# Two feed-forward layers around a state-space mixer on one core: earlier mixer steps, shared table loads, time steps beside z, segment sums in fp32r

## The chip, the cores and the metric

The kernel runs on one core of a Trainium2 chip. The metric is the device time in microseconds (us) of one execution. All times here are in us unless ns is written. The engines are named as the profile names them: PE is TensorE (PEld its weight loads), DVE is VectorE, ACT is ScalarE, POOL is GpSimd, SP is SyncE, which here only issues DMAs.

## The reference, cut to what matters

The input is x, 8 sequences of 512 tokens with 128 features. The layer is a feed-forward half step (side 0), a state-space mixer, and the feed-forward half step again (side 1), each after a layer norm and each added to x.

```
def ffn(x):                                   # 64 routed experts, top 8, and 2 shared ones
    probs = softmax(x @ router_w + router_b)
    tw, ti = top_k(probs, 8); tw = tw / sum(tw)
    routed = sum_e cw[e] * (silu(x @ w1[e] + b1[e]) @ w2[e] + b2[e])    # H = 32 each
    shared = sum_s silu(x @ sw1[s] + sb1[s]) @ sw2[s] + sb2[s]          # H = 256 each
    return routed + shared

def attn(u):
    z, xBC, dt = split(u @ W_in.T)            # 256, 512 and 4 columns
    x, B, C = split(silu(causal_conv4(xBC)))  # 4 heads of 64, and 128 and 128
    dt = softplus(dt + dt_bias)
    state = state * exp(dt * A) + dt * B x    # scan over the tokens
    y = state C + D * x
    return rmsnorm(y * silu(z)) @ W_out.T

x = x + 0.5 * ffn(norm(x));  x = x + attn(norm(x));  x = x + 0.5 * ffn(norm(x))
```

## The kernel before, in words

**Runs, blocks and slots.** One side of one sequence is a run; there are 16 runs, in the order of the list `RUNS`, so run 5 is side 1 of sequence 0. A run has 20 blocks of 128 hidden rows: 4 shared ones, then 16 that hold four routed experts each. A block is one slot, numbered n from 0 to 319, and run r starts at slot 20r. In slot n PE does `up` of block n (L349 to L351, three fp32r matmuls of 512 columns into one of three `up_ps` banks), then whatever steps are due, then `down` of block n-3 (L363, one fp32 matmul of 512 columns, which the profile shows as two instructions). ACT applies the silu to the bank (L513). For a routed block DVE multiplies it by the gate rows (L645), `gated`. Up n waits until block n-3 has been through that. The gate rows come by DMA: the router's weights are written to DRAM (`rows_out`, L282) and read back, spread over 32 partitions, with four DMAs for a block (L291), through a ring of four buffers.

**Routers.** Each run has a router, whose steps sit at slots counted from the start of the run (the table `RT`): statistics of x and the normalised `r_xn` on DVE (L669), its transposes on PE (L331), copies on ACT, logits on PE (L380), logits and peak on DVE, an exp on ACT (L526) between two loads of function tables (L524 and L531), top 8 and the rest on DVE (L685 to L694), `cwq` on POOL, its transposes on PE, and `weights`. All of them are due before the run starts, between slots -17 and -3. After the run ACT takes out the sum (`ffn_y`, L541), PE transposes it and DVE adds it to x.

**Mixers.** The mixer of sequence b hangs on its anchor, slot 30 + 30b, with the table `MT` of due slots counted from there. Its input is transposed at 2 (PE, bank a). The three-part fp32r products follow: `dt` at 6 as twelve matmuls of 4 columns (L424 to L426), four groups of conv channels at 6, 9, 11 and 13 (L406 to L408), z at 16 and 17 (L401 to L403). A conv group takes four taps: one on ACT (L580) and three on DVE (L749). The softplus of dt needs another pair of table loads on ACT at slot 12 (L545 and L550) and small operations on DVE at 13 (L721 to L738). POOL builds `seg_rhs` (L899) at 15 and 16, PE sums it (L444, one fp32 matmul of 512 columns per tile of 128 tokens) at 18 and 19, and a third session on ACT takes the exps of the sums at 18 (L553 to L562). From 20 on four tiles follow each other every 4 slots to 40: transposes, mask, state, y, and `out`, which DVE adds to x (L805).

**What sets the order.** There is no scheduler. Each engine has its own instruction stream, written by a loop over n. In one slot the streams go: block, mixers (older sequence first), routers, and on PE the downs. An engine works strictly in its stream's order, with waits on semaphores. Four further PSUM banks a, b, c and d are shared by the steps. A step waits until the bank's last reader is done; `bank_uses` writes down the order.

## Time and profile before

| | |
|---|---|
| median of 3 runs | 795.56 us (793.97 to 795.89) |
| profiled execution | 795.32 us, its span 793.6 us |
| PE | busy 734.1 us, 3088 matmul instructions |
| DVE | busy 462.8 us |
| ACT | busy 455.2 us |
| POOL | busy 217.7 us |
| DMA | 77.46 MB in 53706 packets |

PE's busy time says that an instruction was in flight, and its ends are modelled. What a matmul costs is read from one start to the next. In the lists that follow, a row of the timeline gives the start from the span's beginning, the duration, engine, line and operation, the tiles, and how many consecutive instructions it merges. What stands in brackets is the idle time before it and what ended that.

### The profile page before, as it was taken

What the parts mean: (1) busy time and instruction counts of PE and PEld (TensorE: products, weight loads), DVE (VectorE), ACT (ScalarE), POOL (GpSimd) and SP (SyncE); (2) the same over time, 40 slices, a digit from 0 to 9 for tenths busy, and PEclk for the clock granted to TensorE, in tenths of its full rate; (3) what the DMA queues carried; (4) which work ended last, traced back from release to release, by engine and by line L of the source; (5) the groups of instructions that cost most, each with busy time, mean ns of one, the idle gap of its engine ahead of it and who ended that gap; (6) DMA issues with size and microseconds to landing.
All of it is one profiled execution on the core that took longest, in us unless ns stands there. A gap on an engine that the chain in (4) does not pass through costs nothing.

```text
span 793.6 us, 10586 instructions
## 1 busy us (share of the span) xinstructions
PE 734.1 (93%) x3088; PEld 489.6 (62%) x3088; DVE 462.8 (58%) x1233; ACT 455.2 (57%) x744; POOL 217.7 (27%) x380
## 2 busy tenths in 40 slices
...
DMA packets 53706, 77.46 MB, mean 98 GB/s; under 512 B 17808, under 2 KB 17936, under 8 KB 53264
## 3 DMA queue, kind: packets, MB, share of 16 engines
...
q8 instruction: 25, 0.41, 0.2%
...
## 4 chain that ended last, share of the span: by engine, by line
PE 69%; ACT 11%; DVE 11%; issue 3%; POOL 2%; DMA 2%; SPq 1%; DVEq 0%; POOLq 0%; ACTq 0%
PE acc_ps L363 26%; PE up_ps L350 7%; PE up_ps L349 7%; PE up_ps L351 7%; DVE hidden L645 3%; PE b_ps L331 3%; ACT up_ps L513 3%; PE d_ps L487 2%; PE b_ps L380 2%; PE c_ps L444 2%; PE acc_ps L367 2%; ACT L531 1%; ACT L524 1%; DVE gate_chan L749 1%; ACT L550 1%
## 5 line engine op out<-in xcount | busy, mean ns | idle before, releaser
L645 DVE TENSOR_TENSOR hidden<-up_ps,gates 128x512 f32<-128x512 f32 x256 | 173.2, 688 | 267.7 <-ACT up_ps L513 229.2
L363 PE MATMUL acc_ps<-hidden,w 128*128 128x512 f32 x640 | 328.3, 599 | 0.7 <-DVE hidden L645 0.6
L513 ACT ACTIVATE up_ps<-up_ps,small 128x512 f32<-128x512 f32 x256 | 168.1, 662 | 210.0 <-PE up_ps L351 209.7
L349 PE MATMUL up_ps<-xn_hi,w_hi 128*128 128x512 f32 x320 | 245.5, 767 | 12.9 <-DVE hidden L645 12.8
L350 PE MATMUL up_ps<-xn_lo,w_hi 128*128 128x512 f32 x320 | 127.6, 399 | 0.0
L363 PEld LDWEIGHTS acc_ps<-hidden,w 128*128 128x128 f32 x640 | 109.8, 191 | 28.6 <-issue 12.0
L351 PE MATMUL up_ps<-xn_hi,w_lo 128*128 128x512 f32 x320 | 127.4, 398 | 0.0
L349 PEld LDWEIGHTS up_ps<-xn_hi,w_hi 128*128 128x128 f32 x320 | 61.4, 192 | 92.7 <-issue 59.5
L350 PEld LDWEIGHTS up_ps<-xn_lo,w_hi 128*128 128x128 f32 x320 | 61.5, 192 | 70.2 <-issue 69.3
L351 PEld LDWEIGHTS up_ps<-xn_hi,w_lo 128*128 128x128 f32 x320 | 60.8, 190 | 14.5
L513 ACT ACTIVATE hidden<-up_ps,small 128x512 f32<-128x512 f32 x64 | 44.0, 688 | 40.7 <-PE up_ps L351 39.6
L873 POOL TENSOR_TENSOR xn_lo<-r_xT,xn_hi 128x512 fp32r<-128x512 f32 x16 | 20.9, 1306 | 92.1 <-ACT xn_hi L521 92.1
L912 POOL TENSOR_TENSOR dx_after<-tok,dt_after 128x256 f32<-128x256 f32 x24 | 15.0, 626 | 106.6 <-ACT tok L591 106.6
L882 POOL TENSOR_TENSOR probs<-probs,rest 128x256 f32<-128x256 f32 x16 | 11.7, 731 | 111.2 <-DVE rest L690 111.2
L749 DVE SCALAR_TENSOR_TENSOR gate_chan<-a_ps,small,gate_chan 128x511 f32<-128x511 f32 (+2 forms) x48 | 35.7, 744 | 2.7 <-ACT gate_chan L580 2.0
L487 PEld LDWEIGHTS d_ps<-dx,mix 128*128 128x128 f32 x256 | 33.6, 191 | 1.7
L899 POOL TENSOR_TENSOR seg_rhs<-dA,upto 128x512 f32<-128x512 f32 x32 | 32.5, 1043 | 0.0
L487 PE MATMUL d_ps<-dx,mix 128*128 128x64 f32 x256 | 32.0, 268 | 0.0
L914 POOL TENSOR_TENSOR dx<-tok,dt 128x256 f32<-128x256 f32 x32 | 21.4, 670 | 32.7 <-ACT tok L591 32.7
L784 DVE TENSOR_TENSOR mix<-seg,cb_mask 128x512 f32<-128x512 f32 x32 | 24.5, 765 | 1.1
L580 ACT ACTIVATE gate_chan<-a_ps,small 128x512 f32<-128x512 f32 x16 | 12.5, 778 | 21.5 <-PE a_ps L408 21.5
L861 POOL TENSOR_SCALAR r_var<-r_moments 128x4 f32<-128x4 f32 x16 | 3.1, 194 | 75.0 <-DVE r_moments L664 74.6
(165 smaller groups left out, 1115.1 us busy)
## 6 DMA issues: line engine op xcount, KB each, us to landing
...
seg<-in_win SPq DMA_DIRECT2D x1, 386.0 KB, 10.8
```

The source lines that it names most:

```text
L331: last = nc.tensor.transpose(o[:, t * P:(t + 1) * P], tile, m.ident[:, :])
L349: nc.tensor.matmul(o, wh, m.xn_hi[:, r % 2, :], start=True, stop=False)
L350: nc.tensor.matmul(o, wh, m.xn_lo[:, r % 2, :], start=False, stop=False)
L351: nc.tensor.matmul(o, wl, m.xn_hi[:, r % 2, :], start=False, stop=True).then_inc(s["up_ready"], 1)
L363: nc.tensor.matmul(m.acc_ps[:, :], m.w2[:, k * P:(k + 1) * P], m.hidden[:, n % RING, :], start=k == 0, stop=k == BLOCKS - 1).then_inc(s["d ...
L487: last = nc.tensor.matmul(d_ps[:, h * HD:(h + 1) * HD], m.mix[:, t % 2, h, :], m.dx[:, t % 2, h * HD:(h + 1) * HD], start=True, stop=True)
L513: nc.scalar.activation(o if is_routed(n) else m.hidden[:, n % RING, :], o, ACT.Silu, bias=m.small[:, C_B1 + block_of(n):C_B1 + block_of(n) ...
L645: nc.vector.tensor_tensor(m.hidden[:, n % RING, :], m.up_ps[n % UP_BANKS][:, :], m.gates[:, g % GATE_RING, :], ALU.mult).then_inc(s["gated ...
L749: nc.vector.scalar_tensor_tensor(m.chan[:, f - 2, back:], m.bank[bank][:, 0:SEQ - back], m.conv_w[:, f - 2, TAPS - 1 - back:TAPS - back], ...
L784: nc.vector.tensor_tensor(m.mix[:, t % 2, :, :], m.seg[:, t, :, :], m.cb_mask[:, t % 2, :].unsqueeze(1).to_broadcast([P, NH, P]), ALU.mult ...
L899: nc.gpsimd.tensor_tensor(m.seg_rhs[:, t, :, :], m.dA[:, t, :].unsqueeze(2).to_broadcast([P, NH, P]), m.upto[:, :].unsqueeze(1).to_broadca ...
L914: nc.gpsimd.tensor_tensor(by_head(m.dx[:, t % 2, :]), x_tok, heads(m.dt[:, t, :]), ALU.mult).then_inc(s["dx"], 1)
```

## The change

- **Segment sums.** dA is split into an fp32r part and the remainder (two more small operations on DVE). POOL makes two tiles where it made one, `seg_hi` and `seg_lo`, 64 operations in place of 32. They stand at slots 12 to 15 of the mixer in place of 15 and 16. PE multiplies each by an fp32r copy of `after`, two matmuls of 512 columns per tile.
- **dt beside z.** The twelve matmuls of 4 columns go. z is made tile by tile, 260 columns wide, at slots 3, 4, 6 and 8 of the mixer. ACT's silu of a tile is followed by DVE's addition on the last 4 columns of the same bank.
- **Banks and slots.** The anchor is 31 + 30b. The mixer's transposes go from 2 to -1, its normalised input from -2 to -3, the conv groups to 7, 10, 11 and 13 in banks d, c, d, a, the softplus exps from 12 to 10, the small operations from 13 to 11.
- **Sessions.** A run's exp goes into a table session of a mixer where one lies 8 to 24 slots ahead of the run. That holds for 12 of the 16 runs: 4, 7, 10 and 13 share the softplus session, 3, 5, 6, 8, 9, 11, 12 and 14 the session of the decays. All earlier steps of the router go along. Runs 0, 1, 2 and 15 keep a session of their own.
- **Routers.** `xn_hi` is copied from `r_xT` at its own slot, -10, and `xn_lo` follows there. The transposes of `cwq` are due at -2 in place of -3, those of `ffn_y` one slot later than before.
- **Entry.** PE begins with 12 matmuls of ones by ones, and has 4 more behind the first transposes. Run 0's `cwq` is transposed behind up 3 in place of ahead of up 0.

```diff
-SSM_FIRST, SSM_EVERY = 30, 30
+SSM_FIRST, SSM_EVERY = 31, 30
...
-RT = dict(stats=-17, moments=-17, rstd=-16, xn=-15, xnT=-13, logits=-11, peak=-11, shifted=-10, exp=-9,
-          top=-7, rest=-7, top_probs=-6, cwq=-5, cwT=-3, rows_out=0,
-          ffn_y=BLOCKS + LAG, ffn_yT=BLOCKS + LAG + 1, store=BLOCKS + LAG + 5)
+RT_EXP = dict(stats=-8, moments=-8, rstd=-7, xn=-6, xnT=-4, logits=-2, peak=-2, shifted=-1, exp=0)
+RT = dict(xn_hi=-10, top=-7, rest=-7, top_probs=-6, cwq=-5, cwT=-2, rows_out=0,
+          ffn_y=BLOCKS + LAG, ffn_yT=BLOCKS + LAG + 2, store=BLOCKS + LAG + 6)
+
+RT_FIRST = dict(RT, cwT=UP_BANKS, rows_out=SHARED)
+WARM_UP = 12
+WARM_GAP = 4
+EXP_LEAD, EXP_EARLIEST, EXP_OWN = 8, 24, 9
...
-FILL_AT = [16, 17, 6, 9, 11, 13]
-FILLS = 2 + CB
-FILL_BANK = "daadac"
+Z_AT, Z_BANK = [3, 4, 8, 6], "daac"
+Z_ORDER = [0, 1, 3, 2]
+CHAN_AT, CHAN_BANK = [7, 10, 11, 13], "dcda"
 SEG_BANK = "cdac"
-MT = dict(stats=-5, moments=-5, rstd=-4, xn=-2, xnT=2, xT_lo=3, dt=6, neg_abs=7, exp=12, softplus=13,
-          time=13, sums=18, taps=[1, 1, 2], conv_silu=4, seg_rhs=[15, 15, 16, 16], seg=[18, 18, 18, 19],
+MT = dict(stats=-5, moments=-5, rstd=-4, xn=-3, xnT=-1, xT_lo=0, neg_abs=9, exp=10, softplus=11,
+          time=11, sums=18, taps=[1, 1, 2], conv_silu=4, seg_rhs=[12, 13, 14, 15], seg=[18, 18, 18, 19],
           decays=18, pre=20, mix=21, main=23, y=23, state_dec=21, yT=26, rms=27, out=28)
...
+def exp_slot(r):
+
+    side, b = RUNS[r]
+    ready = anchor(b) + MT["out"] + (TPB - 1) * TILE_SLOTS if side else -LEAD
+    fits = [n for n in sessions() if EXP_LEAD <= run_start(r) - n <= EXP_EARLIEST and n + RT_EXP["stats"] >= ready]
+    return fits[-1] if fits else run_start(r) - EXP_OWN
...
+def steps_of(r):
+
+    early = {name: EXP_SLOT[r] - run_start(r) + at for name, at in RT_EXP.items()}
+    return dict(RT if r else RT_FIRST, **early)
...
-                nc.tensor.matmul(m.bank[bank][:, :], m.after[:, :],
-                                 m.seg_rhs[:, t, :, :].rearrange("p h t -> p (h t)"),
-                                 start=True, stop=True).then_inc(s[bank + "_ready"], 1)
...
+                nc.tensor.matmul(m.bank[bank][:, :], m.after_r[:, :],
+                                 m.seg_hi[:, t, :, :].rearrange("p h t -> p (h t)"), start=True, stop=False)
+                nc.tensor.matmul(m.bank[bank][:, :], m.after_r[:, :],
+                                 m.seg_lo[:, t, :, :].rearrange("p h t -> p (h t)"), start=False, stop=True
+                                 ).then_inc(s[bank + "_ready"], 1)
...
+    def keep_busy(count):
+        for _ in range(count):
+            nc.tensor.matmul(d_ps[:, 0:P], m.ones[:, :], m.ones[:, :], start=True, stop=True)
+
+    pe.wait_ge(s["consts"], 1)
+    keep_busy(WARM_UP)
...
+        session_exps(anchor(b) + MT["exp"])
         nc.scalar.preload_act_table(ACT.Silu)
...
+                act.wait_ge(*done(s["yg"], (b - 1) * TPB + t))
+                act.wait_ge(*done(s[bank + "_ready"], nth_use(bank, "z", b, t)))
+                nc.scalar.activation(m.gate[:, t, :], m.bank[bank][:, 0:ZW], ACT.Silu).then_inc(s["z_silu"], 1)
...
+        dve.wait_ge(*done(s["dA"], b))
+        nc.vector.tensor_copy(m.dA_hi[:, :, :], m.dA[:, :, :]).then_inc(s["dA_hi"], 1)
+        dve.wait_ge(*done(s["dA_hi"], b))
+        nc.vector.tensor_tensor(m.dA_lo[:, :, :], m.dA[:, :, :], m.dA_hi[:, :, :].bitcast(F32), ALU.subtract
+                                ).then_inc(s["dA_lo"], 1)
```

**Where it moves instructions: DVE in the mixer of sequence 1.** A row is a line, an operation, its tiles and sizes. `hidden` is the gated product, `gate_chan` with 511, 510 or 509 columns a conv tap, `u` to `dA` the softplus group. Before, from the gated product of slot 73 (anchor + 13) on:

```order
L749 SCALAR_TENSOR_TENSOR gate_chan<-a_ps,small,gate_chan 128x509
L721 TENSOR_SCALAR u<-exp_na 128x16
L723 SCALAR_TENSOR_TENSOR u_err<-u,exp_na 128x16
L724 RECIPROCAL u_inv<-u 128x16
L726 TENSOR_TENSOR u_err<-u_err,u_inv 128x16
L731 TENSOR_TENSOR ln_u<-ln_u,u_err 128x16
L733 SCALAR_TENSOR_TENSOR dt<-dt_raw,ln_u 128x16
L738 TENSOR_TENSOR dA<-dt,a_neg 128x16
L685 MAX top<-probs 128x8 x4
L690 MATCH_REPLACE rest<-top,probs 128x64 x4
L692 TENSOR_REDUCE top_sum<-top 128x4
L694 RECIPROCAL top_inv<-top_sum 128x4
```

Now, from the last rows of slot 72 (anchor + 11) to the gated product of slot 74:

```order
L791 TENSOR_TENSOR dA<-dt,a_neg 128x16
L795 CAST dA_hi<-dA 128x16
L797 TENSOR_TENSOR dA_lo<-dA,dA_hi 128x16
L698 TENSOR_TENSOR hidden<-up_ps,gates 128x512
L807 SCALAR_TENSOR_TENSOR gate_chan<-c_ps,small,gate_chan 128x509
L807 SCALAR_TENSOR_TENSOR gate_chan<-d_ps,small,gate_chan 128x511
L807 SCALAR_TENSOR_TENSOR gate_chan<-d_ps,small,gate_chan 128x510
L738 MAX top<-probs 128x8 x4
L743 MATCH_REPLACE rest<-top,probs 128x64 x4
L745 TENSOR_REDUCE top_sum<-top 128x4
L747 RECIPROCAL top_inv<-top_sum 128x4
L722 TENSOR_SCALAR r_xn<-x_res,r_moments,r_rstd 128x128 x4
```

`r_xn` of run 5 now stands behind run 4's top 8 in slot 73. Before, it stood in slot 85.

**PE at the same place.** These are slots 74 and 75 now (L382 to L384 are an up, L443 to L445 a conv group, L396 a down), and the transposes of `r_xn` in the second of them:

```order
L382 MATMUL up_ps<-xn_hi,w_hi 128x512
L383 MATMUL up_ps<-xn_lo,w_hi 128x512
L384 MATMUL up_ps<-xn_hi,w_lo 128x512
L443 MATMUL a_ps<-xT_hi,wc_hi 128x512
L444 MATMUL a_ps<-xT_lo,wc_hi 128x512
L445 MATMUL a_ps<-xT_hi,wc_lo 128x512
L396 MATMUL acc_ps<-hidden,w 128x512
L382 MATMUL up_ps<-xn_hi,w_hi 128x512
L383 MATMUL up_ps<-xn_lo,w_hi 128x512
L384 MATMUL up_ps<-xn_hi,w_lo 128x512
L364 MATMUL b_ps<-ident,r_xn 128x128 x4
L396 MATMUL acc_ps<-hidden,w 128x512
```

Before, the same stretch held no such step (L349 to L351 an up, L363 a down, L401 to L403 half of z, in slots 75 and 76):

```order
L349 MATMUL up_ps<-xn_hi,w_hi 128x512
L350 MATMUL up_ps<-xn_lo,w_hi 128x512
L351 MATMUL up_ps<-xn_hi,w_lo 128x512
L363 MATMUL acc_ps<-hidden,w 128x512
L349 MATMUL up_ps<-xn_hi,w_hi 128x512
L350 MATMUL up_ps<-xn_lo,w_hi 128x512
L351 MATMUL up_ps<-xn_hi,w_lo 128x512
L401 MATMUL d_ps<-wz_hi,xT_hi 128x256
L402 MATMUL d_ps<-wz_hi,xT_lo 128x256
L403 MATMUL d_ps<-wz_lo,xT_hi 128x256
```

The transposes of `r_xn` now come two slots behind the DVE slot that makes it, as before, but in the middle of the conv taps.

**POOL there.** Before, in slots 74 to 76:

```order
L882 TENSOR_TENSOR probs<-probs,rest 128x256
L899 TENSOR_TENSOR seg_rhs<-dA,upto 128x512 x2
L888 TENSOR_TENSOR cwq<-probs,top_inv 128x4x16 x4
L899 TENSOR_TENSOR seg_rhs<-dA,upto 128x512 x2
L904 TENSOR_TENSOR dt_after<-dt,decay 128x16
```

Now, in slots 73 to 76:

```order
L959 TENSOR_TENSOR seg_hi<-dA_hi,upto 128x512
L961 TENSOR_TENSOR seg_lo<-dA_lo,upto 128x512
L959 TENSOR_TENSOR seg_hi<-dA_hi,upto 128x512
L961 TENSOR_TENSOR seg_lo<-dA_lo,upto 128x512
L941 TENSOR_TENSOR probs<-probs,rest 128x256
L959 TENSOR_TENSOR seg_hi<-dA_hi,upto 128x512
L961 TENSOR_TENSOR seg_lo<-dA_lo,upto 128x512
L947 TENSOR_TENSOR cwq<-probs,top_inv 128x4x16 x4
L959 TENSOR_TENSOR seg_hi<-dA_hi,upto 128x512
L961 TENSOR_TENSOR seg_lo<-dA_lo,upto 128x512
```

POOL now starts on the segment tiles in the slot in which DVE makes `r_xn`.

## Rows read from the trace of the kernel before

**Rows 1.** The page's first part: busy time, share of the span, instructions

```profile
PE 734.1 (93%) x3088; PEld 489.6 (62%) x3088; DVE 462.8 (58%) x1233; ACT 455.2 (57%) x744; POOL 217.7 (27%) x380
```

**Rows 2.** Timeline of PE: a block, the dt matmuls, two segment sums

```profile
82.64 0.39 PE L350 MATMUL up_ps<-xn_lo,w_hi 128*128 128x512 f32 x1
...
84.19 0.39 PE L350 MATMUL up_ps<-xn_lo,w_hi 128*128 128x512 f32 x1
...
84.65 0.17 PE L424 MATMUL d_ps<-wz_hi,xT_hi 128*128 128x4 f32 x1
...
85.91 0.48 PE L406 MATMUL a_ps<-xT_hi,wc_hi 128*128 128x512 f32 x1
...
114.95 1.02 PE L444 MATMUL d_ps<-seg_rhs,after 128*128 128x512 f32 x2
...
115.81 1.02 PE L444 MATMUL a_ps<-seg_rhs,after 128*128 128x512 f32 x2
```

**Rows 3.** Timeline of the entry and run 0's gates: PE, SP, DVE

```profile
20.73 0.78 PE L349 MATMUL up_ps<-xn_hi,w_hi 128*128 128x512 f32 x1
...
24.73 9.58 SPq L291 DMA_DIRECT2D gates<-gate_rows  x21
...
28.11 0.69 DVE L645 TENSOR_TENSOR hidden<-up_ps,gates 128x512 f32<-128x512 f32 x1 [8.88 <-DMA gates<-gate_rows]
...
57.28 0.69 DVE L645 TENSOR_TENSOR hidden<-up_ps,gates 128x512 f32<-128x512 f32 x1 [1.26 <-DMA gates<-gate_rows]
```

**Rows 4.** Waits list, us in total, times, longest

```profile
PE a_ps L331 <- DVEq L808: 6.1, 7, 1.3
```

**Rows 5.** Timeline of PE, the up of slot 96 and that of slot 97

```profile
240.69 0.40 PE L350 MATMUL up_ps<-xn_lo,w_hi 128*128 128x512 f32 x1
...
245.73 0.40 PE L350 MATMUL up_ps<-xn_lo,w_hi 128*128 128x512 f32 x1
```

**Rows 6.** Timeline of slots 73 to 78, the mixer of sequence 1

```profile
180.50 1.28 ACT L545 ACT_TABLE_LOAD   x1
...
182.25 0.40 PE L350 MATMUL up_ps<-xn_lo,w_hi 128*128 128x512 f32 x1
...
183.57 0.66 ACT L513 ACTIVATE up_ps<-up_ps,small 128x512 f32<-128x512 f32 x1
...
185.62 0.17 DVE L721 TENSOR_SCALAR u<-exp_na 128x16 f32<-128x16 f32 x1
...
186.92 0.60 DVE L685 MAX8 top<-probs 128x8 f32<-128x64 f32 x4
...
188.66 0.69 DVE L645 TENSOR_TENSOR hidden<-up_ps,gates 128x512 f32<-128x512 f32 x1
...
189.27 1.52 DVE L749 SCALAR_TENSOR_TENSOR gate_chan<-c_ps,small,gate_chan 128x511 f32<-128x511 f32 x2
...
194.05 0.40 PE L350 MATMUL up_ps<-xn_lo,w_hi 128*128 128x512 f32 x1
```

**Rows 7.** Timeline of PE in slots 43 and 44, the mixer of sequence 0

```profile
100.34 0.39 PE L350 MATMUL up_ps<-xn_lo,w_hi 128*128 128x512 f32 x1
...
102.74 0.63 PE L331 MATMUL b_ps<-ident,ffn_y 128*128 128x128 f32 x4 [1.77 <-ACT ffn_y L541]
103.20 1.88 PE L363 MATMUL acc_ps<-hidden,w 128*128 128x512 f32 x4
```

**Rows 8.** Groups by form: busy, mean ns, idle before them

```profile
L899 POOL TENSOR_TENSOR seg_rhs<-dA,upto 128x512 f32<-128x512 f32 x32 | 32.5, 1043 | 0.0
```

**Rows 9.** Timeline of DVE and POOL: four normalising operations alone, then beside POOL

```profile
109.28 1.11 DVE L669 TENSOR_SCALAR r_xn<-x_res,r_moments,r_rstd 128x128 f32<-128x128 f32 x4
...
140.88 2.13 DVE L715 TENSOR_SCALAR xn<-x_res,moments,rstd 128x128 f32<-128x128 f32 x4
140.91 0.62 POOL L914 TENSOR_TENSOR dx<-tok,dt 128x256 f32<-128x256 f32 x1
...
142.06 0.61 POOL L921 TENSOR_TENSOR state_dec<-state,decay 128x256 f32<-128x256 f32 x1
```

**Rows 10.** Stretch 161 to 165: length, PE, PEld, DVE, ACT, POOL busy, PEclk

```profile
161.00:165.00 4.00, 3.82 (x8) 2.38 (x9) 0.24 (x2) 0.78 (x1) 0.00 (x0) 0.59 0.20 70
```

More of the change, by code:

```diff
@@ L80, in anchor, with sessions @@
     return SSM_FIRST + SSM_EVERY * b
+def sessions():
+    return sorted(anchor(b) + MT[name] for b in range(BATCHES) for name in ("exp", "decays"))
+def exp_slot(r):
[3 more added lines that the diff above has]
+    return fits[-1] if fits else run_start(r) - EXP_OWN
+EXP_SLOT = [exp_slot(r) for r in range(len(RUNS))]
+def steps_of(r):
+    early = {name: EXP_SLOT[r] - run_start(r) + at for name, at in RT_EXP.items()}
+    return dict(RT if r else RT_FIRST, **early)
+STEPS = [steps_of(r) for r in range(len(RUNS))]
 def runs_at(n):
-    return [(r, n - run_start(r)) for r in range(len(RUNS)) if RT["stats"] <= n - run_start(r) <= RT["store"]]
+    return [(r, n - run_start(r)) for r in range(len(RUNS)) if STEPS[r]["stats"] <= n - run_start(r) <= RT["store"]]
 def mixers_at(n):
@@ L128, in bank_uses @@
                 use("a", "xnT", b)
-            if rel == MT["dt"]:
-                use("d", "dt", b)
-            for f in range(FILLS):
-                if rel == FILL_AT[f]:
-                    use(FILL_BANK[f], "fill", b, f)
+            for t in Z_ORDER:
+                if rel == Z_AT[t]:
+                    use(Z_BANK[t], "z", b, t)
+            for c in range(CB):
+                if rel == CHAN_AT[c]:
+                    use(CHAN_BANK[c], "chan", b, c)
             if rel == MT["sums"]:
@@ L542, in router, with router_exp, session_exps @@
                                  scale=0.5).then_inc(s["ffn_y"], 1)
+    def router_exp(r):
+        act.wait_ge(*done(s["shifted"], r))
+        nc.scalar.activation(m.probs[:, r % 2, :, :], m.logits[:, r % 2, :, :], ACT.Exp).then_inc(s["probs"], 1)
+    def session_exps(n):
+        for r in range(len(RUNS)):
+            if EXP_SLOT[r] == n:
+                router_exp(r)
     def softplus_exps(b):
@@ L607, in win_hi @@
     def win_hi():
+        act.wait_ge(s["consts"], 4)
+        nc.scalar.activation(m.after_r[:, :], m.after[:, :], ACT.Copy).then_inc(s["after_r"], 1)
         act.wait_ge(s["win_in"], 16)
@@ L740, in time_steps, with tap @@
                                 ).then_inc(s["dA"], 1)
-    def tap(b, f, back):
-        bank = FILL_BANK[f]
-        i = (b * CB + (f - 2)) * (TAPS - 2) + (back - 1)
+        dve.wait_ge(*done(s["dA"], b))
[3 more added lines that the diff above has]
+                                ).then_inc(s["dA_lo"], 1)
+    def tap(b, c, back):
+        bank = CHAN_BANK[c]
+        i = (b * CB + c) * (TAPS - 2) + (back - 1)
         if back == 1:
-            dve.wait_ge(*done(s["tap0"], b * CB + (f - 2)))
+            dve.wait_ge(*done(s["tap0"], b * CB + c))
         else:
```

191 lines of the change are left out of this document (95 added, 96 removed).

## The prediction

> **What bounds the kernel now.** I read the page first: PE is in flight for 93% of the span, the others for 27 to 58% [rows 1]. So the end is set by PE's own work plus the stretches in which PE waits. To tell these apart I took PE's timeline and measured from one start to the next, since the ends are modelled. A block takes 1.55 (82.64 to 84.19). Two fp32r matmuls of 512 columns take 0.46 (84.19 to 84.65), so 0.23 each, and an fp32 one takes 0.86 (114.95 to 115.81) [rows 2]. The block is therefore 3 x 0.23 + 0.86, and PE has nothing to spare in it. Four transposes take 0.46 (102.74 to 103.20) [rows 7]. With these prices I worked out what each slot should last, from its list of matmuls, and compared it with the distance between its up and the next.
>
> Almost every slot lasts what its work costs. The rest, about 50 us in all between the entry and the end, sits in five places:
>
> - Mixers of odd sequences (1, 3, 5, 7), slots anchor + 15 to + 17. From 182.25 to 194.05 are 11.8 us for three blocks (4.65), z (twelve matmuls of half the columns, 1.4) and one group of transposes: 6.5 of work, 5.3 of waiting [rows 6]. The four come to 21.7.
> - Even ones, anchor + 14: PE wants to transpose at 100.34 + 0.46 and does so at 102.74, since ACT was at its table session: 1.9 [rows 7], with 0.4 more three slots on, four times 9.6.
> - Anchor + 6, where a conv group wants bank a behind `out` of the same slot: 5.04 us for 4.0 of work (1.55, dt 1.26, 0.69, `out` 0.46) [rows 5]. Seven mixers have it, 9.0 in all (0.7 to 2.3 each).
> - Anchor + 2, the same bank: seven idle times of 6.1 [rows 4], start to start 7.8.
> - The entry: the first up starts at 20.73 [rows 3].
>
> **The change part by part.** The sum is made against the span of the profiled execution, 793.6. Its device time was 795.32, 1.7 more, and the median 795.56.
>
> *Segment sums.* 32 fp32 matmuls of 0.86 become 64 of 0.23: 32 x 0.40 = -12.8. They stand in a stretch where PE did not wait, so this counts in full.
>
> *dt.* Twelve matmuls of 4 columns last from 84.65 to 85.91, 1.26 [rows 2]; eight mixers, -10.1. The 4 columns more in z cost 4/256 of 1.4 each, +0.2. The matmuls of ones lie before 20.73, where PE has nothing to do, and cost nothing; without that cover twelve would be 12 x 0.86/4, some 3 us.
>
> *Banks.* The conv groups now want a bank at least two slots behind its last reader, so the 9.0 goes. The transposes of the mixer's input come one slot behind `out`, not in the same. By DVE's list there (product, state, y, normalising, product, `out`) I get 0.5 us still, seven times: 7.8 becomes 3.5.
>
> *Entry.* Run 0's gates come at 28.11 to 57.28, 16 in 29.2 us, each behind four DMAs that SP issues one after the other from 24.73 on [rows 3]. That is 1.9 a block against PE's 1.55, and up 22 waits for the last one. So ups that start six or seven us earlier gain nothing by themselves; what counts is by how much `weights` is earlier. The router's chain loses a copy and a POOL step ahead of the exp. Bounds are 0 and the 4 us from 20.73 to 24.73, and I take -2.0. Whether the ones raise the clock changes only this term.
>
> *Sessions.* Where a run's exp joins a session, ACT saves two table loads of 1.28 [rows 6]. The waits at anchor + 14 to + 17 (21.7 and 9.6) came from there, and I let them go. But look at what is late next. The router's early steps move with the exp, and `r_xn` of another run is now due on DVE at anchor + 12, with its transposes on PE at anchor + 14. Between them stand the taps and softplus. Worked out for the mixer of sequence 1, with 0 at the start of up 71: ACT's silu ends at 1.55. The session takes 3.07 (180.50 to 183.57) [rows 6] and 0.4 for the guest exp, then a conv tap 0.7 and silu 72 0.6: 6.3. DVE then has, without a gap, the product 0.61 (188.66 to 189.27), two taps 1.52, softplus 1.30 (185.62 to 186.92) and 0.4 for the two new operations, product, three taps 2.25, and top 8 and rest 1.74 (186.92 to 188.66) [rows 6]. That makes 14.9, and only then comes `r_xn`. It took 1.11 with POOL idle and 2.13 beside back-to-back POOL operations of 0.6 [rows 9]. POOL now starts the segment tiles right behind `dA_lo`, eight operations of 1.04 [rows 8], so I take 2.13: `r_xn` is there at 17.0. PE reaches its transposes after four blocks (6.2), three conv groups (2.1), `out` (0.5) and one up (0.7): 9.4. It waits 7.6, four times 30.4.
>
> For even mixers the slots there are shared blocks without a product, no guest exp and no top 8. The same count gives `r_xn` at 13.0 and PE at 9.9, so 3.1 in all, with `ffn_y` inside it; four times 12.4.
>
> A wait of 7.6 has a second price. Behind the wait and small matmuls around 160, the granted clock of 161 to 165 was 0.59 [rows 10], which lies between the two levels, so part of the stretch ran at 1.2 GHz. It lost 0.41 x 4 = 1.6. I count that behind each of the four long waits, 6.6, and nothing behind the even ones, since the 1.8 before 102.74 was followed by none.
>
> Queued behind the waiting transposes on PE are a down and all further ups, so the wait moves everything. POOL has room: even with 8 x 1.04 and `cwq` its last segment tile is done at 20.4, and PE wants it at about 28. From about 2.0 an operation it would bind.
>
> The sum: 793.6 - 12.8 - 10.1 + 0.2 - 2.0 - 9.0 - 4.3 - 21.7 - 9.6 + 30.4 + 12.4 + 6.6 = 773.7. With 1.7 around it, **775**.
>
> On `r_xn` the page "SBUF — State Buffer" of the Trainium skill (section "Who interferes with whom") says that DVE in a two-port mode and GpSimd take one port pair in turn, and that the loser is blocked for the whole instruction. By that rule each of the four normalising operations would wait for one POOL operation, which is the second rival.
>
> **Rivals.**
>
> 1. *No new waits.* The DVE list has gaps that PE's later arrival fills, or the earlier waits vanish and nothing takes their place. Then 30.4, 12.4 and 6.6 go: 726. For: DVE is only 58% busy. Against: the list between the session and `r_xn` is strictly in order, and each item has its row. Halfway cases lie at 726 to 750.
> 2. *Four POOL operations.* 2.13 against POOL operations of 0.6 looks like one each. With 1.04 each, `r_xn` takes 4.2 in even mixers, and in odd ones, where POOL is also at shorter steps, 3.1: 4 x 2.1 + 4 x 1.0 = 12.4 more: 788.
> 3. *Slower: the clock falls behind every wait.* If rival 2 holds, the even waits are 5.2 long. Should the clock then fall there too, and the odd `r_xn` take the whole 4.2, this adds 4 x 1.6 + 4 x 1.1 = 10.8: 798.5. Stretches twice as long at 1.2 GHz would make it 805 and more. [...] Against: the 1.8 idle before 102.74 brought nothing [rows 7].
>
> **How the numbers follow.** The forecast (755 to 783) gets 0.50, rival 1 0.15, rival 2 0.25, rival 3 0.08, anything else 0.02. The lowest sum with all waits is 759: `r_xn` at 1.11 takes off 8.2 and the clock 6.6. The range is 748 to 792; it leaves out most of rival 1 and rival 3. A difference of 0.3% (2.4 us) is about what a measurement of this kernel can tell. Faster by more than that gets 0.88, within it 0.05, slower 0.07.
>
> **What would show it.** Right: PE's waits name DVE `r_xn` with some 40 us in eight or more waits, the longest 7 to 10; the segment sums' starts are 0.23 apart; the dt matmuls' 10 us are gone and no conv group waits for bank a; the clock dips behind the long waits; run 0's gates come every 1.9. Wrong: `r_xn` waits under 2 us (rival 1), 3 to 4 us for its four operations (rival 2), or PE waiting for POOL's segment tiles. The prediction falls most easily on the 43 us of `r_xn`, which rest on one count of DVE's list.

## The result: slower by 2.4%, and the profile after

The changed kernel takes 813.75 us (median of 4 runs, 811.42 to 814.39) against 794.76 for the kernel before beside it. The ratio is 1.0239, with a 95% interval of 1.0219 to 1.0258. The prediction was 775.0, faster. The profiled execution took 814.1, its span is 812.0. Of the variants below only e4 had runs in a slower state, two of ten (808.6 and 809.3, the profiled one among them): without them its median is 795.5 in place of 796.2, and its ratio leaves them out.

The page of the changed kernel: busy times, then PE's busy tenths and granted clock in 40 slices.

```profile
PE 728.2 (90%) x3024; PEld 491.1 (60%) x3024; DVE 483.4 (60%) x1273; ACT 421.7 (52%) x737; POOL 254.4 (31%) x412
...
PE   7799959996999699969996999699969996999997
...
PEclk7999989997999799989997999799989997999999
```

Against [rows 1] PE's share fell from 93% to 90% while the span grew, so PE waits more. The holes stand in eight places, evenly spaced, one for each mixer, and the clock falls at every one. The list of PE's waits (us in total, times, longest) names them:

```profile
PE b_ps L364 <- DVE r_xn L722: 37.8, 6, 8.1
PE b_ps L364 <- DVEq L752: 31.8, 4, 8.0
```

L364 are transposes on PE, L722 the normalising of a router's input, L752 the release of bank b behind the update of x. An odd mixer first, the one of sequence 1, with 0 of the prediction's count at up 71 (about 175.4). Timeline of DVE, POOL and PE:

```profile
190.00 2.94 DVE L722 TENSOR_SCALAR r_xn<-x_res,r_moments,r_rstd 128x128 f32<-128x128 f32 x4
...
189.86 0.72 POOL L941 TENSOR_TENSOR probs<-probs,rest 128x256 f32<-128x256 f32 x1
190.54 1.04 POOL L959 TENSOR_TENSOR seg_hi<-dA_hi,upto 128x512 fp32r<-128x512 f32 x1
191.54 1.04 POOL L961 TENSOR_TENSOR seg_lo<-dA_lo,upto 128x512 fp32r<-128x512 f32 x1
...
193.09 1.09 PE L364 MATMUL b_ps<-ident,r_xn 128*128 128x128 f32 x4 [8.10 <-DVE r_xn L722]
193.97 1.91 PE L396 MATMUL acc_ps<-hidden,w 128*128 128x512 f32 x2
194.89 1.41 PE L382 MATMUL up_ps<-xn_hi,w_hi 128*128 128x512 f32 x1
196.11 0.63 PE L383 MATMUL up_ps<-xn_lo,w_hi 128*128 128x512 f32 x1
```

`r_xn` began at 14.6 on that count, where the prediction has 14.9, and PE reached its transposes at 9.6, where it has 9.4. The wait is 8.1 against 7.6. Behind it the four transposes take 0.88 (193.09 to 193.97), where [rows 7] have 0.46, and the down and the up's first matmul 2.14 (193.97 to 196.11), which are 1.09 by the prices of [rows 2].

The even mixer of sequence 0, the same view:

```profile
104.62 4.18 DVE L722 TENSOR_SCALAR r_xn<-x_res,r_moments,r_rstd 128x128 f32<-128x128 f32 x4
108.72 0.68 DVE L698 TENSOR_TENSOR hidden<-up_ps,gates 128x512 f32<-128x512 f32 x1
109.32 0.73 DVE L807 SCALAR_TENSOR_TENSOR gate_chan<-d_ps,small,gate_chan 128x509 f32<-128x509 f32 x1
109.97 0.68 DVE L698 TENSOR_TENSOR hidden<-up_ps,gates 128x512 f32<-128x512 f32 x1
110.57 1.52 DVE L807 SCALAR_TENSOR_TENSOR gate_chan<-a_ps,small,gate_chan 128x511 f32<-128x511 f32 x2
112.01 0.68 DVE L750 TENSOR_TENSOR x_res<-b_ps,x_res 128x512 f32<-128x512 f32 x1
...
103.68 1.04 POOL L961 TENSOR_TENSOR seg_lo<-dA_lo,upto 128x512 fp32r<-128x512 f32 x1
...
109.67 1.04 POOL L961 TENSOR_TENSOR seg_lo<-dA_lo,upto 128x512 fp32r<-128x512 f32 x1
...
104.24 0.60 PE L364 MATMUL b_ps<-ident,ffn_y 128*128 128x128 f32 x4
112.80 1.12 PE L364 MATMUL b_ps<-ident,r_xn 128*128 128x128 f32 x4 [7.96 <-DVEq L752]
```

Two groups of transposes want bank b in one slot. The second may start only when DVE has added the first to x (L750), and that addition stands in DVE's list behind `r_xn`, two gating products and three taps. `r_xn` itself takes 4.18, four times the 1.04 of a POOL tile [rows 8]; eight such tiles stand one behind the other from 102.68 to 110.71. The clock in the same stretch (length, PE, PEld, DVE, ACT, POOL busy, granted clock, DMA share, GB/s):

```profile
104.00:108.00 4.00, 0.84 (x6) 0.50 (x4) 4.00 (x5) 1.21 (x2) 4.00 (x5) 1.00 0.00 0
108.00:112.00 4.00, 0.00 (x0) 0.00 (x0) 3.96 (x6) 0.00 (x0) 2.71 (x3) 0.72 0.20 58
112.00:116.00 4.00, 3.20 (x8) 2.07 (x9) 0.69 (x2) 0.60 (x1) 0.00 (x0) 0.50 0.32 73
```

PE was idle from 104.8 to 112.8, and when its work came back it found 1.2 GHz (0.50).

### The profile page after: what moved, and what is told of

It reads as the page before. It is cut to its first block, busy times and chain, and to the rows that moved or that the text cites. A ratio compares the mean times of both kernels' runs of the same rounds, so it can differ in the third digit from the quotient of the medians.

```text
span 812.0 us, 10627 instructions
## 1 busy us (share of the span) xinstructions
PE 728.2 (90%) x3024; PEld 491.1 (60%) x3024; DVE 483.4 (60%) x1273; ACT 421.7 (52%) x737; POOL 254.4 (31%) x412
## 4 chain that ended last, share of the span: by engine, by line
PE 76%; DVE 13%; ACT 5%; issue 2%; SPq 2%; DMA 1%; POOL 1%; DVEq 0%; ACTq 0%; POOLq 0%
PE acc_ps L396 30%; PE up_ps L382 8%; PE up_ps L383 8%; PE up_ps L384 8%; DVE gate_chan L807 4%; PE d_ps L518 3%; PE b_ps L364 3%; DVE r_xn L722 3%; DVE hidden L698 2%; PE b_ps L415 2%; PE acc_ps L400 2%; SPq L324 2%; PE a_ps L509 1%; PE a_ps L500 1%; PE c_ps L484 1%
## 5 line engine op out<-in xcount | busy, mean ns | idle before, releaser
L396 PE MATMUL acc_ps<-hidden,w 128*128 128x512 f32 x640 | 338.6, 616 | 4.4 <-ACT ffn_y L579 3.3
L382 PE MATMUL up_ps<-xn_hi,w_hi 128*128 128x512 f32 x320 | 252.8, 790 | 2.7 <-DVE hidden L698 2.2
L396 PEld LDWEIGHTS acc_ps<-hidden,w 128*128 128x128 f32 x640 | 112.5, 196 | 29.0 <-issue 6.5
L384 PE MATMUL up_ps<-xn_hi,w_lo 128*128 128x512 f32 x320 | 128.4, 401 | 0.0
L382 PEld LDWEIGHTS up_ps<-xn_hi,w_hi 128*128 128x128 f32 x320 | 62.6, 196 | 82.2 <-issue 64.8
L364 PE MATMUL b_ps<-ident,r_xn 128*128 128x128 f32 x64 | 14.6, 372 | 69.7 <-DVE r_xn L722 37.8
L384 PEld LDWEIGHTS up_ps<-xn_hi,w_lo 128*128 128x128 f32 x320 | 61.4, 192 | 15.0
L550 ACT ACTIVATE hidden<-up_ps,small 128x512 f32<-128x512 f32 x64 | 43.4, 688 | 26.3 <-PE up_ps L384 25.4
L364 PEld LDWEIGHTS b_ps<-ident,r_xn 128*128 128x128 f32 x64 | 9.9, 188 | 73.5 <-issue 40.8
L959 POOL TENSOR_TENSOR seg_hi<-dA_hi,upto 128x512 fp32r<-128x512 f32 x32 | 33.3, 1041 | 36.8 <-DVE dA_lo L797 36.8
L557 ACT ACTIVATE r_xT<-b_ps 128x512 f32<-128x512 f32 x16 | 9.5, 596 | 62.3 <-PE b_ps L364 62.3
L722 DVE TENSOR_SCALAR r_xn<-x_res,r_moments,r_rstd 128x128 f32<-128x128 f32 x64 | 37.4, 645 | 2.4 <-POOL r_rstd L923 1.5
L988 POOL TENSOR_SCALAR mean_sq<-sum_sq 128x1 f32<-128x1 f32 x32 | 6.5, 202 | 94.7 <-ACT square L649 93.5
L807 DVE SCALAR_TENSOR_TENSOR gate_chan<-d_ps,small,gate_chan 128x511 f32<-128x511 f32 (+2 forms) x48 | 35.6, 742 | 0.6
L961 POOL TENSOR_TENSOR seg_lo<-dA_lo,upto 128x512 fp32r<-128x512 f32 x32 | 33.3, 1041 | 0.0
```

The lines of the kernel that those rows point to most:

```text
L364: last = nc.tensor.transpose(o[:, t * P:(t + 1) * P], tile, m.ident[:, :])
L382: nc.tensor.matmul(o, wh, m.xn_hi[:, r % 2, :], start=True, stop=False)
L384: nc.tensor.matmul(o, wl, m.xn_hi[:, r % 2, :], start=False, stop=True).then_inc(s["up_ready"], 1)
L396: nc.tensor.matmul(m.acc_ps[:, :], m.w2[:, k * P:(k + 1) * P], m.hidden[:, n % RING, :], start=k == 0, stop=k == BLOCKS - 1).then_inc(s["d ...
L550: nc.scalar.activation(o if is_routed(n) else m.hidden[:, n % RING, :], o, ACT.Silu, bias=m.small[:, C_B1 + block_of(n):C_B1 + block_of(n) ...
L722: last = nc.vector.tensor_scalar(m.r_xn[:, p, t, :], x_of(b, t), m.r_moments[:, p, t, 0:1], m.r_rstd[:, p, t:t + 1], ALU.subtract, ALU.mult)
```

## The experiments

All are variants of the changed kernel or of the kernel before. Each was compared with the kernel before on the same chip, and times are medians. The kernel before had medians of 794.6 to 795.7 in them.

| run | what it is | us | ratio to before |
|---|---|---|---|
| e1 | changed, POOL's tiles behind `r_xn` | 794.8 | 0.9995 [0.9984, 1.0005] |
| e2 | changed, `r_xn` early on DVE | 779.9 | 0.9802 [0.9782, 0.9823] |
| e3 | changed, PE kept busy in the waits | 802.1 | 1.0082 [1.0067, 1.0097] |
| e4 | changed, without shared sessions | 796.2 | 1.0022 [1.0001, 1.0044] |
| e5 | before + fp32r segment sums | 810.8 | 1.0208 [1.0180, 1.0235] |
| e6 | changed, update of x first in its slot | 806.2 | 1.0144 [1.0124, 1.0164] |
| e7 | e2 + e6, softplus later, top 8 later | 786.9 | 0.9895 [0.9874, 0.9915] |
| e8 | before + POOL's products made twice | 830.0 | 1.0449 [1.0417, 1.0482] |
| e9 | changed, no segment or session part | 797.4 | 1.0026 [1.0008, 1.0043] |
| e10 | changed, without the entry part | 814.2 | 1.0239 [1.0220, 1.0258] |
| e11 | e7 with top 8 at its old slot | 772.0 | 0.9706 [0.9684, 0.9728] |
| e12 | changed, without the segment part | 814.0 | 1.0245 [1.0221, 1.0270] |
| e13 | e11 without the segment part | 773.7 | 0.9732 [0.9704, 0.9759] |
| e14 | e11 without shared sessions | 792.8 | 0.9972 [0.9952, 0.9992] |

### What the two long waits are made of: e1, e2, e3, e6

**e1, the sharing of DVE and POOL.**

```diff
                 pool.wait_ge(*done(s["dA_lo"], b))
+                if t == 0:
+                    for r in range(len(RUNS)):
+                        if EXP_SLOT[r] == anchor(b) + MT["decays"]:
+                            pool.wait_ge(*done(s["r_xn"], r))
```

> The changed kernel, but POOL's first segment tile of a mixer also waits until the `r_xn` of the run whose exp sits in that mixer's decays session is done. Nothing else moves. Theory A (sharing: each DVE normalising operation waits for a POOL operation of 1.04 in flight): the four `r_xn` operations take 1.1 in place of 2.9 (odd mixers) and 4.2 (even ones); the waits of 8.1 and 8.0 shrink by 1.8 and 3.1, eight mixers, so 19.6 less than 814: about 794. If the shorter waits also keep the clock up, 5 to 10 less again. Theory B (`r_xn` is slow there for another reason, or PE waits for something else behind it): 811 to 815. Against both: the segment tiles end about 3 us later; PE wants them at anchor + 18, so a wait for `seg_rhs` there would show as a slower time.

Measured: 794.8, 19.0 less than 813.8. The group of `r_xn` in the changed kernel and in e1 (busy us, mean ns):

```profile
L722 DVE TENSOR_SCALAR r_xn<-x_res,r_moments,r_rstd 128x128 f32<-128x128 f32 x64 | 37.4, 645 | 2.4 <-POOL r_rstd L923 1.5 <-DVE x_res L750 0.2
```

```profile
L722 DVE TENSOR_SCALAR r_xn<-x_res,r_moments,r_rstd 128x128 f32<-128x128 f32 x64 | 17.7, 339 | 2.4 <-POOL r_rstd L923 1.5 <-DVE x_res L750 0.2
```

DVE's 64 operations lose 19.7 and the kernel 19.0. Theory A.

**e2, the place in DVE's list.** `rstd` and `xn` one slot earlier, and `r_xn` issued ahead of the mixer's steps:

```diff
-RT_EXP = dict(stats=-8, moments=-8, rstd=-7, xn=-6, ...
+RT_EXP = dict(stats=-8, moments=-8, rstd=-8, xn=-7, ...
...
+        for r, rel in runs_at(n):
+            if rel == STEPS[r]["xn"]:
+                router(r, rel)
         for b, rel in mixers_at(n):
```

> The changed kernel with one thing moved: `r_xn` of every router one slot earlier and on DVE ahead of the mixer's steps of that slot (so ahead of softplus, dA_hi and dA_lo, and three to five conv taps), with rstd in the slot of its moments. Theory A (the place in DVE's list makes the waits): `r_xn` is made before PE wants it in odd mixers, 4 x (9.7 + 1.2) = 44 us go; in even ones the wait for `r_xn` goes and what is left is the bank b wait for the sequence's update, some 3 of 9.5 each, so 4 x 6 = 24 go: about 746, and 770 if half of it comes back as waits for logits or for the segment tiles. Theory B (the lost time is POOL's doing, softplus itself being late): little changes, over 800.

Measured: 779.9, 33.9 less, nearer to the 770 of theory A with its returns than to 746. PE's waits in e2:

```profile
PE up_ps L382 <- DVE hidden L698: 17.3, 10, 2.6
PE b_ps L364 <- DVEq L752: 15.7, 4, 4.0
...
PE b_ps L364 <- DVE r_xn L722: 2.1, 1, 2.1
```

The group of `r_xn` in e2:

```profile
L722 DVE TENSOR_SCALAR r_xn<-x_res,r_moments,r_rstd 128x128 f32<-128x128 f32 x64 | 17.8, 342 | 10.5 <-POOL r_rstd L927 10.5
```

So e2 moves two things: ahead of softplus, `r_xn` is also clear of POOL's tiles, and its 64 operations take 17.8 as in e1. The 33.9 therefore include what e1 gives (19.0), and the place in the list is worth some 15 beyond it. The waits for `r_xn` are gone but for one. In odd mixers DVE works from 174.7 to 189 without a gap, and now the ups wait for its gating products instead, so DVE's list is still the limit there. In even ones the bank is left, 4.0 each.

**e3, the clock.** In front of the eight waiting groups:

```diff
+                    pe.wait_ge(*done(s["c_read"], nth_use("c", "chan", b, 1)))
+                    for _ in range(24):
+                        nc.tensor.matmul(c_ps[:, 0:P], m.ones[:, :], m.ones[:, :], start=True, stop=True)
             bank_free("b", "xnT", r)
```

> The changed kernel with 24 matmuls of ones (128 columns fp32, 0.86/4 = 0.215 each, 5.2 together) ahead of the eight groups of transposes that wait 8 us, into bank c, which is free there. They fill the wait and do no useful work. Theory A (behind a wait the clock is at its lower level and each long wait costs about 2.5 more, in its own slot and the next: transposes 1.1 for 0.46, a down 1.9 for 0.86, an up 1.4 for 0.7): the waits end when they did, the work behind them is at 2.4 GHz, so 8 x 2 to 8 x 3 less: 790 to 798, and the granted clock of the whole run back to 0.99. Theory B (the clock dips cost nothing that a wait would not have cost): 812 to 815. If the ones outlast the wait, slower than 815.

Measured: 802.1, 11.7 less than without the ones, which do no useful work. The mean granted clock is 0.983, from 0.947. Windows of e3:

```profile
104.00:108.00 4.00, 4.00 (x32) 3.59 (x31) 3.96 (x5) 1.39 (x3) 4.00 (x5) 1.00 0.00 0
...
112.00:116.00 4.00, 2.52 (x11) 1.66 (x12) 1.35 (x2) 0.85 (x2) 0.00 (x0) 1.00 0.43 96
```

So the clock costs some 1.5 a mixer or more. Theory A's 2 to 3 is too high, or bank c was not free in time: e3 has a new wait for it, 7.9 in four.

**e6, the chain through bank b.** DVE's loop issues the update of x first in its slot; nothing else moves.

> The changed kernel with one thing moved on DVE alone: the update of x from bank b (behind the `ffn_y` transposes) is issued first in its slot, ahead of the gating product and the conv taps. It tests the even mixers' wait of 8.0, which the records lay on that update. Theory A (bank b is the last thing there: the update ends at 112.8 and would end right behind `r_xn`, at about 109.5): the even wait falls from 8.0 to 4.8, four times 3.2, so 814 - 12.8 = 801. Theory B (`r_xn` itself is what ends the wait, the update is only the last to be recorded): 811 to 815.

Measured: 806.2, 7.6 less. The direction is theory A's, the size 60% of it.

```profile
PE b_ps L364 <- DVEq L752: 23.6, 4, 5.9
```

The wait falls from 8.0 to 5.9. The expectation left out that the gating product and the tap of the slot before (108.72 to 109.97 above) stay ahead of the update.

### What each part is worth: e5, e8, e9, e10, e4

**e5, the segment sums alone, in the order of before.**

> The kernel before with one part of the change alone: the segment sums as two fp32r matmuls over dA_hi and dA_lo, made by eight POOL products of 1.04 in place of four, with the two small operations on DVE behind dA. Its slots, banks, dt group and table sessions stay as before. Theory A (the term of the sum, 32 x 0.40): 795 - 12.8 = 782, with the starts of the two matmuls 0.23 apart. Theory B (the eight POOL operations are the part that costs: in this order `r_xn` of the even mixers also stands beside them, 1.1 becoming 2 to 4 four times, and the tiles come late): the gain is eaten in part or whole, 787 to 797, with new waits of PE for `r_xn` or for `seg_rhs`.

Measured: 810.8. That is not the gain of 12.8, and beyond theory B, which reckoned with 797 at most. 16.2 slower, so 29 us are lost beside the gain. They are not all waits. In PE's list `r_xn` has 21.0 (before 10.3), `cwq` 19.5 (12.3) and `hidden` 14.1 (12.8), some 19 more, and the mean granted clock is 0.975 in place of 0.995.

**e8, POOL's four more operations alone.**

```diff
+                nc.gpsimd.tensor_tensor(m.seg_more[:, t, :, :], m.dA[:, t, :].unsqueeze(2).to_broadcast([P, NH, P]),
+                                        m.upto[:, :].unsqueeze(1).to_broadcast([P, NH, P]), ALU.mult)
```

> The kernel before, in which POOL makes each of the 32 products for the segment sums twice, the first time into a tile that nobody reads: eight operations of 1.04 a mixer in place of four, as in the changed kernel, but no fp32r matmul and no new operation on DVE. It tests why the segment part alone, which takes 12.8 us of PE's work away, took the kernel from 794.6 to 810.8. Theory A (POOL's four more operations do it, through `r_xn` beside them and `cwq` behind them): they cost 16.2 + 12.8 = 29 us of waits whichever matmul follows, so 794.6 + 29 = about 824, and `r_xn` beside them lasts 2 to 4. Theory B (the fp32r form or the two operations on DVE cost it, by a clock that falls or by a later start): 795 to 800.

Measured: 830.0, 34.3 over the 795.7 beside it (theory A: 29). So the loss needs neither the fp32r form nor the two operations on DVE: PE waits for `r_xn` 20.4 and for `cwq` 20.3 here, nearly as in e5. POOL at the mixer of sequence 1, in the kernel before and in e8, each with PE's transposes of `cwq`:

```profile
189.19 2.04 POOL L899 TENSOR_TENSOR seg_rhs<-dA,upto 128x512 f32<-128x512 f32 x2
191.19 1.16 POOL L888 TENSOR_TENSOR cwq<-probs,top_inv 128x64 f32<-128x64 f32 x4
...
192.49 0.63 PE L331 MATMUL b_ps<-ident,cwq 128*128 128x128 f32 x4 [1.40 <-POOL cwq L888]
```

```profile
191.90 1.04 POOL L900 TENSOR_TENSOR seg_more<-dA,upto 128x512 f32<-128x512 f32 x1
192.90 1.04 POOL L902 TENSOR_TENSOR seg_rhs<-dA,upto 128x512 f32<-128x512 f32 x1
193.90 1.14 POOL L889 TENSOR_TENSOR cwq<-probs,top_inv 128x64 f32<-128x64 f32 x4
...
195.19 0.63 PE L332 MATMUL b_ps<-ident,cwq 128*128 128x128 f32 x4 [3.38 <-POOL cwq L889]
```

`cwq` queues behind the tiles, and PE waits 2.0 more for it. In even mixers `r_xn` stands beside the tiles: 1.11 before [rows 9], 3.37 here at 109.37. Against the kernel before, slot anchor + 17 is 2.0 to 3.5 longer in each of the eight mixers, 20.4 in all. In three of the odd ones the next slot is some 3.0 longer as well (9.0 in all): there the clock falls behind the longer wait, to 0.50 from 360 to 364. POOL is busy for 31% of the span in the changed kernel, yet at this place it is the critical engine.

**e9, dt beside z with the banks and the entry.**

> The changed kernel without its segment part and without its session part: the sums are one fp32 matmul over one POOL tile as before, and every router has its own table loads at its old slots. Left are dt beside z, the new banks and slots, and the entry. Theory A (the terms of the prediction hold for these parts: -10.1 + 0.2 for dt, -9.0 and -4.3 for the banks, and the session waits of before stay): 795 - 23 = 772, and with a few us of waits for `r_xn` beside POOL up to 776. Theory B (the earlier taps and softplus do harm by themselves): 785 to 797. Against the 796.2 of the version that has the segment part as well, theory A makes that part worth +20 here, theory B about 0 or a gain.

Measured: 797.4, no gain, theory B. PE has some 10 us less to do and loses it again. The waits for `hidden` are 12.8, as before. Those for `r_xn` are 15.7, of which 13.2 lie behind the entry, where the kernel before has 1.6 (10.3 in all, 8.7 at the entry). The mean granted clock is 0.978 in place of 0.995, and there is a new wait,

```profile
PE d_ps L516 <- DVE mix L837: 10.9, 5, 2.6
```

This one comes from the undoing. With the anchor one slot later, the table session of a run (here 128.38 to 131.39 on ACT) follows right on the first tile's `tok`, and `mix` waits behind the gating product that these table loads delay. So e9 and e4 undo less cleanly than they seem to, and dt and the banks by themselves may well take less than 797. How much less was not measured.

**e10, the entry.**

> The changed kernel with the entry part undone: no matmuls of ones, and the first run's `cwT` and `rows_out` at the slots of all other runs. Theory A (run 0 is bound by its gate DMAs, so ups that start seven us earlier give nothing, and the -2.0 of the prediction was `weights` less than 1 us earlier, eaten by the cold clock): 812 to 816. Theory B (the early start or the warm clock gives what the prediction took or more): 816 to 821.

Measured: 814.2 against 813.75: nothing, as theory A has it. The first up starts at 13.50 in the changed kernel and at 20.44 here, and run 0's last gating product at 57.56 and 56.95. Nor did the ones have the clock up in time here. With them, the first ups of the changed kernel follow each other at 0.43 a matmul (PE timeline):

```profile
14.09 0.63 PE L383 MATMUL up_ps<-xn_lo,w_hi 128*128 128x512 f32 x1
14.52 0.63 PE L384 MATMUL up_ps<-xn_hi,w_lo 128*128 128x512 f32 x1
14.95 0.63 PE L382 MATMUL up_ps<-xn_hi,w_hi 128*128 128x512 f32 x1
```

This is not so in every profile. In that of e12, with the same ones, they stand 0.23 apart from the start:

```profile
13.54 0.40 PE L383 MATMUL up_ps<-xn_lo,w_hi 128*128 128x512 f32 x1
13.78 0.40 PE L384 MATMUL up_ps<-xn_hi,w_lo 128*128 128x512 f32 x1
14.01 0.39 PE L382 MATMUL up_ps<-xn_hi,w_hi 128*128 128x512 f32 x1
```

**e4, the sessions.** `EXP_EARLIEST` is 0, so no run's exp joins a session.

> The changed kernel with the session move undone alone: no exp joins a softplus or decays session, every run has its own two table loads nine slots ahead of its start, and the router's steps before it stand where they stood before (`r_xn` 15 slots ahead, transposes 13 ahead). The segment sums, dt beside z, the banks and the entry stay as changed. Theory A (the move of `r_xn` between softplus and the taps is what made the kernel slower, by about 76 us in eight mixers, and it removed 31): about 814 - 76 + 31 = 769, and at the least under 780. Theory B (another part of the change, the banks, z in four groups or POOL's eight segment tiles, eats the gain): 795 or more.

Measured: 796.2, 17.6 less than the changed kernel, theory B's side: undoing the session part takes away less than half of what theory A gave. Runs at their own slots also meet the tiles (the 64 operations of `r_xn` take 26.3, PE waits 23.6 for it), and the clash told under e9 is here too (`mix`, 10.9). That these two make up the rest is argued from the waits, not tested.

### A version that beats both, and the parts within it: e7, e11 to e14

**e7** joins e2 and e6, puts softplus and the time steps two slots later and the tiles at 14 to 17. Top 8 went three slots later, not two as the expectation says, and `cwT` one, into the slot of the sums.

> The changed kernel with all that the runs so far point to: `r_xn` one slot earlier and ahead of the mixer's steps on DVE; the update of x first in its slot; softplus and the time steps at anchor + 13 in place of + 11, and the segment tiles at + 14 to + 17, so that POOL's tiles start behind `r_xn` and the taps come before softplus; top 8 and rest two slots later. No matmul is added or taken away. Theory A (the lost time is DVE's list between anchor + 10 and + 17, with what hangs on it): against the 779.9 of the version with `r_xn` early alone, the even bank wait (4 x 4.0) and the odd waits for `hidden` (4 x 3.7) go in most part, and with them 1 to 2 of slow clock each: 750 to 760. Theory B (DVE has no room in those slots whatever the order, since it works from 174.7 to 189 without a gap there): 770 to 785. If the late segment tiles bind, waits for `seg_rhs` at anchor + 18.

Measured: 786.9, worse than e2 alone. Moving top 8 made new waits:

```profile
PE b_ps L463 <- DVE logits L729: 9.5, 4, 2.4
PE a_ps L364 <- DVEq L868: 8.9, 4, 2.2
```

**e11** takes that move back:

```diff
-RT = dict(xn_hi=-10, top=-4, rest=-4, top_probs=-3, cwq=-3, cwT=-1, ...
+RT = dict(xn_hi=-10, top=-7, rest=-7, top_probs=-6, cwq=-5, cwT=-2, ...
```

> As the version that gave 786.9, but with top 8, rest, top_probs, cwq and cwT at the slots of the changed kernel. There top 8 and rest stood three slots later and cwT one, in the slot of the sums, and the trace had PE wait for `logits` at the sums (4.3 a time, four times) and at the transposes of the mixer's input behind a late `out` (3.6, four times). So against the changed kernel it moves `r_xn` one slot earlier and ahead of the mixer's steps, the update of x first in its slot, softplus and time steps two slots later and the segment tiles to 14 to 17. Theory A (those two waits came from top 8 alone): 787 - 14.5 - some of 17 + up to 7 that return as waits for `hidden` = 764 to 774. Theory B (DVE is full there, one wait goes and another comes): 775 to 785.

Measured: 772.0, in theory A's range. Its mechanism holds in part: the wait for bank a is gone, but the one for `logits` stands on, now at the transposes of `cwq` (10.0 in four, up to 2.7). The version is 2.9% faster than the kernel before and 5.1% than the changed one, with every matmul of the changed one and nothing but the order moved.

**e12 and e13, the segment part undone, in the changed kernel and in e11.**

> The changed kernel with its segment part alone undone: one fp32 matmul over one POOL tile per 128 tokens, four POOL operations a mixer at 12 to 15, no dA_hi and dA_lo. Theory A (in the changed order `r_xn` stands beside the tiles whether there are four or eight; it starts some 2 us behind them, so with four it still meets one or two, and PE's 12.8 come back in full): 814 + 12.8 - 4 to - 9 = 818 to 823. Theory B (the four more operations cost here what they cost in the order of before, about 29): 814 + 12.8 - 29 = 798.

> The best version so far (772.0) with the segment part undone in the same way. There the tiles start behind `r_xn`, so POOL's four more operations meet no `r_xn`. Theory A (kept clear, the segment part is worth its whole term): 772.0 + 12.8 = 785. Theory B (even there the eight operations delay `cwq` and others by as much as PE saves): 770 to 776.

Measured: 814.0 against 813.75, and 773.7 against 772.0. In neither order is the segment part worth its 12.8. e12 comes out nearer to theory A (818 to 823) than to B and hits neither. Its waits suggest why: 32.8 for `r_xn` and 24.2 for bank b, in place of 37.8 and 31.8. With four tiles fewer the waits shrink by 12.6, as much as PE pays for the longer matmuls. e13 is theory B's. In e11 no `r_xn` meets the tiles (1.11 each), and still only 1.7 are left, which is within the 0.3% of a measurement. The windows behind the wait of about 2.7 at slot 138 (length, PE busy, granted clock, DMA share, GB/s), e13 first:

```profile
340.00:343.00 3.00, 3.00 (x8) 0.53 0.09 22
343.00:346.00 3.00, 3.00 (x13) 0.90 0.19 57
```

```profile
340.00:343.00 3.00, 3.00 (x11) 0.50 0.18 44
343.00:346.00 3.00, 3.00 (x7) 0.50 0.55 126
```

In e11 three of the four segment sums fall into the slow stretch, and their matmuls start 0.43 apart:

```profile
343.70 0.63 PE L473 MATMUL d_ps<-seg_hi,after_r 128*128 128x512 f32 x1
344.13 0.63 PE L475 MATMUL d_ps<-seg_lo,after_r 128*128 128x512 f32 x1
```

Two of them cost 0.86 there, what one fp32 matmul costs at full clock [rows 2]. In e13 most of the sums come when the clock is back. Counted over the cost of their work, slots 76 to 80 and their likes in the four odd mixers take about 10 us more in e11 than in e13, 5.5 of it in slots 139 and 259, where the slow stretch is longest. That is most of the 11 missing. What keeps e11's clock down longer is not settled.

**e14, the shared sessions within e11.**

> The best version so far (772.0) with the session part undone: every router has its own two table loads nine slots ahead of its run, and `r_xn` 16 slots ahead. Theory A (the shared sessions are worth what the prediction gave them, some 31 us of waits at anchor + 14 to + 17 less what DVE's list gives back): 785 to 800. Theory B (the guests are worth nothing, their saved table loads lie in ACT's idle time): 768 to 776.

Measured: 792.8, so 20.8 more, theory A. Once `r_xn` is out of the way the shared sessions are the best part of the change. Some of the 20.8 is the clash told under e9: its waits for `mix` are in e14 too (10.9, five times).

## Why the prediction was wrong, step by step

The predicted span was 773.7 and the measured one 812.0, 38.3 more. The three misses below (33, 5 and 2) come to 40. Excess below means the time from one up to the next less the cost of the matmuls between them at the prices of [rows 2].

- **The diagnosis of before** held: PE's own work and five places of waiting.
- **Odd mixers, 30.4 and 6.6.** Mechanism, place and start right. The excess is 9.7 in the slot and 0.05 to 1.4 in the next: some 42 for four against 37.0. `r_xn` took 2.9 for the 2.13 assumed, and the slow clock about 2.5 for 1.6. Missed by 5. (The items of DVE's list add up to 14.7, where the prediction writes 14.9; `r_xn` began at 14.6.)
- **Even mixers, 12.4.** This is the step that failed: some 45 measured (9.6 in the slot, 1.0 to 1.4 in the one before, up to 1.4 in the one behind). Missed by 33. The prediction has `r_xn` at 13.0 by 2.13 a group, and it came at 15.0 by 4.18, as the second rival says (4 x 2 = 8). It has nothing of bank b: the change moved `ffn_yT` into the slot of `r_xn`'s transposes, and the update of x between the two stood behind `r_xn` on DVE, 4.0 more each (16). I had followed DVE's list and PE's list, and not asked in which order the bank is passed on. The rest (9, so 2.2 a mixer) is the clock behind the wait.
- **The clock behind even waits, counted at nothing.** I took the 1.8 idle before 102.74 as the measure, and with waits of 8 the clock fell in all eight mixers. The third rival states this: even waits of 5.2, and the clock falling behind them too. It came, but for the odd `r_xn` (2.9, not 4.2), and ended higher than its 798.5, since the bank was not in it.
- **Segment sums, -12.8.** The matmuls cost what was said (starts 0.23 apart at full clock). The step "POOL has room" failed: it asked only whether the tiles come in time for PE, not who stands beside them or behind them in POOL's queue. Alone, the part costs 16 (e5). In the changed kernel it is worth 0.2, in e11 1.7.
- **dt and banks, -10.1 + 0.2 - 9.0 - 4.3.** The work and those waits are gone: no conv group waits for bank a, and the mixer's transposes do not wait for it. But together they gave nothing in e9. There the time came back as waits for DVE and a slower clock, in part by the undoing itself. Whether they give their 23 once the order is right was not tested.
- **Entry, -2.0.** Zero (e10). The reason, run 0's gate DMAs, was right.
- **Old session waits, -21.7 and -9.6.** Gone in their place; 20.8 is what the sessions give in e11.

The rule of the second rival holds here. `r_xn` beside back-to-back POOL tiles is 4.18 = 4 x 1.04 and 1.11 once they are kept away (e1). By the page "SBUF — State Buffer" of the Trainium skill (section "Who interferes with whom"), with DVE in a two-port mode the engine that issues second is blocked for the other's whole instruction, and the trace agrees. I had taken the row with POOL operations of 0.6 [rows 9], where the loss was 1.0 in all, and did not scale it to tiles of 1.04, though the tile's price was in [rows 8].
